# mLSTM stage on one core: statistics in one block, GpSimd powers over four columns, three batches normalised by ScalarE, keys by tokens through transposes

## The edit

All four batches' statistics run ahead of everything else on VectorE, with a column of minus the mean for each. GpSimd's power takes the four columns that the norm needs, and a product beside it makes the shift; the power for the residual comes later. ScalarE normalises batches 0, 1 and 2, GpSimd batch 3. The logarithm is put ahead of the copy of the keys. `ktok` is made by four transposes of `kT` and one copy, the values are projected alone (256 columns), two chunks to a bank, and the banks 6 and 7 are dealt out anew.

```diff
 PE
+            def turn_k(b):
+                pe.wait_ge(k_in.sem, k_in.at(b, 1))
+                for c in range(C):
+                    last = nc.tensor.transpose(k_bank(b)[:, chunk(c)], kT[b % 2][:, chunk(c)], ident[:, :])
+                last.then_inc(kv_t.sem, 1)
-                    last = product(nc, kv_bank(b, c)[:, 0:NKV], cut(yT[b], a, k, chunk(c)), cut(wp, a, k, slice(0, NKV)), k == 0, k == KD - 1)
+            def project_v(b, n):
...
+                for c in (2 * n, 2 * n + 1):
+                    for k in range(KD):
+                        last = product(nc, v_bank(b, n)[:, c % 2 * D:(c % 2 + 1) * D], cut(yT[b], a, k, chunk(c)),
+                                       cut(wp, a, k, Vc), k == 0 and c % 2 == 0, k == KD - 1)
+                last.then_inc(kv_t.sem, 1)
...
             project_k(0)
             project_q(0)
-            for c in range(C):
-                project_kv(0, c)
+            project_v(0, 0)
+            turn_k(0)
+            project_v(0, 1)
...
-                project_kv(b + 1, 0)
                 score(n + 1)
+                turn_k(b + 1)
                 local_state(b, 0)
                 weighted(b, 0)
                 if b:
                     turn_h(b - 1, 1)
-                project_kv(b + 1, 1)
-                project_kv(b + 1, 2)
+                project_v(b + 1, 0)
                 score(n + 2)
                 local_state(b, 1)
                 weighted(b, 1)
+                project_v(b + 1, 1)
                 if b:
                     project_out(b - 1, 1)
-                project_kv(b + 1, 3)
                 output_gate(b + 1, 0)
 ACT
-            splitting.split_high(act, 0, 1)
+            turn_scale(0)
             turn_scale(1)
             act.wait_ge(cols_loaded, 32)
             high_y(0)
+            splitting.split_high(act, 0, 1)
+            turn_scale(2)
             high_y(1)
-            turn_scale(3)
             high_y(2)
...
-            copy_k(0)
             act.wait_ge(dve_rows, Y1)
             nc.scalar.activation(row[3][f, :], row[2][f, :], ACT.Ln).then_inc(act_rows, 1)
+            copy_k(0)
             act.wait_ge(const_ready, CONSTANTS)
             copy_q(0)
-            copy_kv(0, 0)
-            copy_kv(0, 1)
-            copy_kv(0, 2)
+            copy_values(0, 0)
+            copy_keys(0)
+            copy_values(0, 1)
             act.wait_ge(dve_rows, G_ROW)
             nc.scalar.activation(gr[R:2 * R, :], row[5][0:R, :], ACT.Copy).then_inc(act_rows, 1)
-            copy_kv(0, 3)
...
-                copy_kv(b + 1, 0)
+                copy_keys(b + 1)
                 weights(n + 2)
                 evict(b, 0)
...
-                copy_kv(b + 1, 1)
-                copy_kv(b + 1, 2)
+                copy_values(b + 1, 0)
                 weights(n + 3)
                 evict(b, 1)
-                copy_kv(b + 1, 3)
+                copy_values(b + 1, 1)
 POOL
             def roots(b):
                 pool.wait_ge(vars_ready.sem, vars_ready.at(b, 1))
-                nc.gpsimd.tensor_tensor(out=rr[:, b, :, :]..., in0=vv[b % 2][:, :, :]..., in1=g.minus_half[:, 0:2 * C], op=ALU.pow)...
+                nc.gpsimd.tensor_tensor(out=rr[:, b, 1, :], in0=vv[:, 1, b, :], in1=g.minus_half[:, 0:C], op=ALU.pow)...
+                pool.wait_ge(rooted.sem, rooted.at(b, 1))
+                pool.wait_ge(vars_ready.sem, vars_ready.at(b, 2))
+                nc.gpsimd.tensor_tensor(out=shift[:, b, :], in0=minus_mean[:, b, :], in1=rr[:, b, 1, :], op=ALU.mult).then_inc(shifted, 1)
...
-            roots(0)
-            scale_x(0)
-            roots(1)
-            roots(2)
-            scale_x(2)
-            roots(3)
+            for b in range(B):
+                roots(b)
+            scale_x(B - 1)
             for t in v1:
                 nc.gpsimd.memset(t[:, :, :], 1.0).then_inc(CONST.sem, CONST.one())
+            for b in range(B):
+                residual_roots(b)
 DVE
-            statistics(0)
-            statistics(1)
-            shifts(1)
-            statistics(2)
-            splitting.split_low(dve, 0, 1)
+            for b in range(B):
+                statistics(b)
             dve.wait_ge(cols_loaded, 32)
             nc.vector.tensor_scalar(out=gate_bias15[:, :], ...)
             low_y(0)
-            statistics(3)
-            shifts(3)
+            splitting.split_low(dve, 0, 1)
             low_y(1)
             low_y(2)
-            splitting.split_low(dve, 1, PROJECT)
             low_y(3)
-            splitting.split_low(dve, PROJECT)
+            splitting.split_low(dve, 1)
```

More of the change, by code:

```diff
@@ L226, in mlstm_phase @@
     NKV = P + D
-    Kc, Qc, Oc = slice(0, P), slice(NKV, NKV + P), slice(NKV + P, NKV + P + D)
+    Kc, Vc, Qc, Oc = slice(0, P), slice(P, NKV), slice(NKV, NKV + P), slice(NKV + P, NKV + P + D)
     VW = H * V1
@@ L269, in mlstm_phase @@
     st = m("m_st", [P, C, 6])
-    vv, rr, shift = [m(f"m_vv{n}", [P, 2, C]) for n in range(2)], g.roots, m("m_shift", [P, B, C])
+    vv, rr, shift, minus_mean = m("m_vv", [P, 2, B, C]), g.roots, m("m_shift", [P, B, C]), m("m_minus_mean", [P, B, C])
     raw_g = sq[:, 0:2, :].rearrange("p c d -> p (c d)")
@@ L286, in mlstm_phase @@
     NORM = 2 * C + 1
-    norm_steps, vars_ready, rooted, shifted = one("m_norm"), sg("m_vars", 1), sg("m_rooted", 1), one("m_shifted")
+    norm_steps, vars_ready, rooted, shifted = one("m_norm"), sg("m_vars", 2), sg("m_rooted", 1), one("m_shifted")
     y_ready, yT_t, yT_hi, yT_lo, gated = [sg(f"m_y{n}", 1) for n in range(2)], sg("m_yTt", KD), sg("m_yThi", KD), sg("m_yTlo", KD), one("m_gated")
@@ L296, in mlstm_phase @@
     eq_ready, stored, loaded = sg("m_eq", 1), one("m_stored"), [one(f"m_W_loaded{n}") for n in range(RING)]
-    k_t, q_t, kv_t, og_t = sg("m_k_t", 1), sg("m_q_t", 1), sg("m_kv_t", C), sg("m_og_t", 2)
-    k_in, q_in, qt_in, kv_in, og_in = sg("m_k_in", 1), sg("m_q_in", 2), sg("m_qt", 1), sg("m_kv_in", 2 * C), sg("m_og_in", 2)
+    k_t, q_t, kv_t, og_t = sg("m_k_t", 1), sg("m_q_t", 1), sg("m_kv_t", 3), sg("m_og_t", 2)
+    k_in, q_in, qt_in, kv_in, og_in = sg("m_k_in", 1), sg("m_q_in", 2), sg("m_qt", 1), sg("m_kv_in", 3), sg("m_og_in", 2)
+    KEYS, VALUES = (lambda b: 1 if b else 2), (lambda b, n: 3 if n else 2 if b else 1)
     masked, weight, ktil_ready = sg("m_masked", C), sg("m_weight", C), sg("m_ktil", 1)
@@ L310, in mlstm_phase @@
     ends_cols = slice(B * C, B * C + C * R)
[L311 to L316, removed]
+    side = lambda b, n: bank[(6, 7)[(b + 1 + n) % 2]]
+    k_bank = lambda b: side(b, 0) if b else bank[6]
+    q_bank = lambda b: side(b, 1) if b else bank[5]
+    v_bank = lambda b, n: side(b, n) if b else bank[7]
+    og_bank = lambda b, n: side(b, 1) if b else bank[6 + n]
+    hT_bank = lambda b, f: (bank[7], bank[5], bank[6])[f] if b == B - 1 else side(b + 1, f) if f == 0 or b == B - 2 else side(b + 2, 1)
+    out_bank = lambda b, f: (bank[7], bank[4], bank[7])[f] if b == B - 1 else side(b + 1, 0) if f == 0 or b == B - 2 else side(b + 2, 0)
+    assert side(1, 0) is not side(1, 1) and B == 4
     chunks_of = lambda b, f: (0, 2) if f == 0 else (2, 2) if b < B - 1 else (f + 1, 1)
@@ L376, in project_k @@
             def project_k(b):
-                if b:
+                if b >= 2:
                     pe.wait_ge(og_in.sem, og_in.at(b - 1, 2))
+                elif b:
+                    pe.wait_ge(og_in.sem, og_in.at(0, 1))
                 for k in range(KD):
-                    last = product(nc, k_bank[:, :], cut(wp, a, k, Kc), cut(yT[b], a, k), k == 0, k == KD - 1)
+                    last = product(nc, k_bank(b)[:, :], cut(wp, a, k, Kc), cut(yT[b], a, k), k == 0, k == KD - 1)
                 last.then_inc(k_t.sem, 1)
@@ L386, in project_q @@
                 elif b:
-                    pe.wait_ge(og_in.sem, og_in.at(0, 1))
+                    pe.wait_ge(og_in.sem, og_in.at(0, 2))
                 for k in range(KD):
@@ L390, in project_q @@
                 last.then_inc(q_t.sem, 1)
-            def project_kv(b, c):
-                if b == 0:
[L394 to L400, removed]
+            def turn_k(b):
[3 more added lines that the diff above has]
+                last.then_inc(kv_t.sem, 1)
@@ L401, in project_kv @@
+            def project_v(b, n):
+                if b == 0:
+                    if n:
+                        pe.wait_ge(kv_in.sem, kv_in.at(0, VALUES(0, 0)))
+                elif n == 0:
+                    pe.wait_ge(kv_in.sem, kv_in.at(b, KEYS(b)))
+                elif b == 1:
                     pe.wait_ge(q_in.sem, q_in.at(b, 2))
                     pe.wait_ge(qt_in.sem, qt_in.at(b, 1))
-                elif c == 2:
+                else:
                     pe.wait_ge(hT_lo.sem, hT_lo.at(b - 2, 2 * KD))
-                else:
-                    pe.wait_ge(kv_in.sem, kv_in.at(b, 2 * c))
@@ L407, in project_kv @@
-                for k in range(KD):
```

(70 more changed lines are left out.)

## The computation

```python
xn = _layernorm(x, axis=-1)                    # x: 4 batches, 512 tokens, 256 wide
h_in = _rmsnorm(xn, norm1_w)
q = (h_in @ wq).reshape(B, S, H, dqk)...       # 8 heads of 16
k = (h_in @ wk).reshape(B, S, H, dqk)...
v = (h_in @ wv).reshape(B, S, H, dv)...        # 8 heads of 32
o_pre = h_in @ w_og
i_pre = _soft_cap(h_in @ w_ig + b_ig)
f_pre = _soft_cap(h_in @ w_fg + b_fg)
logfg = log_sigmoid(f_pre); Fcum = cumsum(logfg)
Dmat = Fcum[:, None] - Fcum[None, :] + i_pre[None, :]   # causal
m = max(Dmat); C = q k^T / sqrt(dqk) * exp(Dmat - m)
h = C / max(|sum C|, exp(-m)) @ v              # then norm by head, gate, @ w_out
x = x + attention + feed-forward
```

## Baseline

| what | before |
|---|---|
| median of three runs | 755.76 us |
| the profiled execution's own time | 751.22 us |
| its span | 749.5 us |
| PE busy | 700.2 us (93%) |
| DVE busy | 518.4 us (69%) |
| ACT busy | 373.6 us (50%) |
| POOL busy | 140.3 us (19%) |
| PE busy in 0 to 10, 10 to 20, 20 to 30, 30 to 40 us | 0.00, 3.91, 5.93, 9.66 us |
| PE busy from 60 to 140 us | 78.05 of 80 us |
| POOL power of the loop (L797): first one of batch 0, of batch 1 | at 69.08, at 96.55 us |

### One profiled run, no edit

How to read it: one execution, slowest core, us unless ns; L and a number is a source line. 1 busy time by engine, 2 the same in 40 slices (tenths; PEclk the granted TensorE clock), 3 DMA queues, 4 the chain that set the end, 5 groups by cost and what they waited for, 6 DMA issues and landing times. The chain is left out here.

```text
span 749.5 us, 10629 instructions
## 1 busy us (share of the span) xinstructions
PE 700.2 (93%) x4046; PEld 588.8 (79%) x4046; DVE 518.4 (69%) x929; ACT 373.6 (50%) x776; POOL 140.3 (19%) x124
## 2 busy tenths in 40 slices
PE   1799999979989999999999999999898999999997
PEld 1578888868878788887888878887676988888886
DVE  3545565985876466664666646666668898998986
ACT  2478666754754335444354443445546455454541
POOL 7524354430000001000010000100041323303220
PEclk9899999999999999999999999999999999999999
DMA  5048443100000000000000000050000000000000
GB/s 182 0 123 312 132 116 82 65 0 1 1 1 0 1 1 1 1 0 1 1 1 1 0 1 1 1 225 1 1 1 0 1 1 29 1 29 1 1 29 29
DMA packets 21282, 25.78 MB, mean 34 GB/s; under 512 B 976, under 2 KB 19408, under 8 KB 20464
## 3 DMA queue, kind: packets, MB, share of 16 engines
q1 hardware_dynamic: 20576, 23.79, 9.7%
q10 hardware_dynamic: 656, 1.31, 0.5%
HBM read 22.94 MB, written 2.16 MB: 33 GB/s over the span
## 5 line engine op out<-in xcount | busy, mean ns | idle before, releaser
L1133 DVE TENSOR_TENSOR h_raw<-h_s,bank 128x512 f32<-128x512 f32 x104 | 71.5, 688 | 126.8 <-ACT h_s L1123 110.9
L1123 ACT ACTIVATE h_s<-bank 128x512 f32<-128x512 f32 x104 | 62.3, 599 | 170.3 <-PE bank L91 170.2
L1138 DVE TENSOR_TENSOR h_ring_lo<-h_raw,h_ring_hi 128x512 fp32r<-128x512 f32 x104 | 77.0, 741 | 0.1
L1127 ACT ACTIVATE h_ring_hi<-h_raw 128x512 fp32r<-128x512 f32 x104 | 64.9, 624 | 0.5 <-DVE h_raw L1133 0.5
L90 PE MATMUL bank<-fused_lo,h_ring_hi 128*128 128x256 f32 (+1 forms) x224 | 62.6, 280 | 0.0
L2079 ACT ACTIVATE l_s<-bank 128x512 f32<-128x512 f32 x32 | 19.2, 599 | 73.6 <-PE bank L91 73.6
L89 PE MATMUL bank<-l_xT_hi,l_wgu 128*128 128x512 f32 x128 | 52.0, 406 | 3.1 <-DVE l_h L2327 3.0
L89 PE MATMUL bank<-f_yT_hi,mlp_hi 128*128 128x512 f32 x128 | 51.8, 405 | 2.1 <-DVEq L1589 1.2
L90 PE MATMUL bank<-l_xT_lo,l_wgu 128*128 128x512 f32 x128 | 50.9, 398 | 0.0
L91 PE MATMUL bank<-l_xT_hi,l_lo 128*128 128x512 f32 x128 | 50.7, 396 | 0.0
L91 PE MATMUL bank<-f_yT_hi,fused_lo 128*128 128x512 f32 x128 | 50.1, 391 | 0.0
(11 more groups left out here) (336 smaller groups left out, 2019.0 us busy)
## 6 DMA issues: line engine op xcount, KB each, us to landing
m_W<-m_scratch SPq DMA_DIRECT2D x16, 512.0 KB, 6.1
fused_raw<-in_fused SPq DMA_DIRECT2D x1, 3584.0 KB, 16.1
res<-in_x SPq DMA_DIRECT2D x4, 512.0 KB, 6.2
fused_raw<-in_fused SPq DMA_DIRECT2D x2, 1024.0 KB, 8.3
l_raw<-in_layer SPq DMA_DIRECT2D x1, 2048.0 KB, 8.8
out_x<-res SPq DMA_DIRECT2D x16, 128.0 KB, 1.8
l_raw<-in_layer SPq DMA_DIRECT2D x1, 1280.0 KB, 12.9
fused_raw<-in_fused SPq DMA_DIRECT2D x1, 1152.0 KB, 6.5
```

Of the source, the lines that this page charges most:

```text
L1123: self.nc.scalar.activation(self.s[u % 2][r, :], gate[r, :], ACT.Silu).then_inc(self.silu.sem, 1)
L1127: self.nc.scalar.activation(self.unit(i, u)[0], self.product(i, u), ACT.Copy).then_inc(self.hi.sem, 1)
L1133: self.nc.vector.tensor_tensor(out=self.product(i, u), in0=self.s[u % 2][r, :], in1=up[r, :], op=ALU.mult).then_inc(self.hidden.sem, 1)
L1138: self.nc.vector.tensor_tensor(out=lo, in0=self.product(i, u), in1=f32(hi), op=ALU.subtract).then_inc(self.lo.sem, 1)
```

## On the chip

Run time went down by 1.5%.

The changed kernel takes 742.06 us (median of four executions, 738.25 to 746.73) against 755.76 us; the ratio is 0.9848, with a 95% interval of 0.9809 to 0.9887. Its four executions are 738.25, 738.95, 745.17 and 746.73 us, with mean granted TensorE clocks of 0.997, 0.995, 0.988 and 0.983. The profiled one took 738.95 us with a span of 737.0 us; the one before took 751.22 us with a span of 749.5 us. So the profiles differ by 12.5 us in span. The gates' tanh in the table is the first row operation on the gates' projection of all four batches, on which every decay hangs; a power of the loop is the GpSimd instruction for the norm by head.

What follows compares the result with a forecast made beforehand. GpSimd's series of powers and scalings was taken to bound the opening, until just before 35.91 us. From 755.8 us, 7.5 (opening), 0.6 (logarithm) and 1.2 (loop) were taken off: 746.5 us, range 742.0 to 751.0.

Steps and rivals of the forecast that it cites:

- What bounds the opening: Until the gates' last matmul, just before 35.91 us: GpSimd's serial powers (1.67 us or more) and scalings (4.84 us) limit, not TensorE.
- How much the opening gives: Opening: the last gates product ends near 27.5 us in place of 35.9, 8.4 us less, cut to 7.5.
- The cut for VectorE: Opening: gain cut from 8.4 to 7.5 us, as VectorE holds all statistics ahead of its first low part.
- Shorter powers: GpSimd's series in the opening: half of every power is taken out; one over four columns takes about 1.01 us.
- The logarithm ahead of the keys: After the gates: the logarithm no longer waits for the copy of the keys, 0.6 us less.
- Keys by transposes: Loop: 24 products a batch shrink from 384 to 256 columns, less four transposes; 1.2 us counted for three batches.
- The rival, 767 us: Loop: keys' turn behind a score slips copy and weights a chunk, 20.6 us over three batches; slower by over 0.2%: 0.04.

Runs made afterwards that it cites:

- a second session: The changed kernel run once more, nothing changed, six executions for the spread between them: 745.51 us median, ratio 0.9876 to the kernel before.

## Review

### Why the prediction was right in its direction, and too small in one term

The main cause of the outcome: the opening no longer runs at the pace of GpSimd. With the opening changed alone (the statistics in one block, powers over four columns, ScalarE normalising three batches) the kernel took 740.98 us, 10 us less than the 751 us of the kernel before at a like clock (0.995 or more), and the whole change brings 12 us at such a clock.

- **What bounds the opening.** The prediction named GpSimd's series of powers and scalings. Right: with GpSimd normalising batches 0 and 2 again and all else as changed, the gates' tanh started 4.2 us later at like speed of the first gates' products (5.5 us later than in the profile where they ran at full speed), and the time rose by 5.3 to 6.2 us (744.8 to 745.2 us against 739 to 739.5 us at a clock of 0.995).
- **How much the opening gives.** Forecast was a gates' end near 27.5 us in place of 35.9 us, 8.4 us, cut to 7.5 us. Measured, the tanh starts 11.07 us earlier in a profile of the changed kernel in which the first gates' products are 0.23 us apart (full speed), and 9.82 us earlier in one in which they are 0.43 us apart (half speed). This is the step that failed, and it failed in its own sum: 16.6 us for the first batch's gates, three batches at 2 to 2.5 us and a last set of products of 1.6 us make 24 to 26 us, which is what came (15.88 us for the first, then 2.73, 2.72 and 2.03 us to the next ones, and 25.04 us for the tanh); the 27.5 us had no row under it.
- **The cut for VectorE.** Another 0.9 us was taken off as VectorE now holds all statistics ahead of its first low part. The sign was wrong. VectorE was done with them at 13.27 us and went on without idle time with the first low part, whose input had just come, and the block is itself a gain: with batch 3's statistics put behind the first low part GpSimd idled 4.08 us, the tanh started 2.0 us later at like speed of the first products (3.3 us against the profile at full speed), and the time at a clock of 0.995 was 741.3 and 743.5 us. Part of that came by VectorE's own work, as the low part of the gates' weights stood behind the block as well. In the kernel before, 2.28 us of GpSimd's idle time ahead of its third power had this cause. The prediction had read the costs of GpSimd's instructions and not this wait between them.
- **Shorter powers.** A power over four columns took 1.01 to 1.04 us, against 1.65 us over eight, as forecast; but with powers over eight columns put back the tanh started only 0.4 us later. The time of that kernel, 742.5 us at a clock of 0.995, is 3 us above the changed one's, and no run shows why.
- **The logarithm ahead of the keys.** Forecast 0.6 us. From the tanh to the row sum behind the logarithm (the output `m_gr` on VectorE) it was 6.51 us before and 5.87 us after: 0.64 us.
- **Keys by transposes.** Forecast 1.2 us, cut from three times 0.6. From the first to the last power of the loop it was 83.68 us before and 82.71 us after, 0.97 us less. With the opening alone it was 83.68 us again, so this part is that of the keys and values. The first power came 0.5 us nearer to the first weights besides (14.57 us against 15.09, and 15.08 with the opening alone). So logarithm, keys and values together brought 2.0 us, where 1.8 us were forecast.
- **The rival, 767 us.** It held that the copy of the keys behind a score would make the weights slip by a chunk in each batch. It did not: ScalarE copied the keys without idle time and went on with the weights, and from the first power of one batch to that of the next it was 27.86 and 26.91 us, against 27.47 and 27.88 us before, where a slip of a chunk would have added 6.9 us.

ScalarE's timeline of the changed kernel at that place:

```profile
47.52 1.25 ACT L639 ACTIVATE m_q<-bank,odd_even 128x512 f32<-128x512 f32 x2
48.66 0.59 ACT L645 ACTIVATE m_ktok<-bank 128x512 f32<-128x512 f32 x1
49.14 0.99 ACT L667 ACTIVATE m_W<-m_W,m_tg 128x128 f32<-128x128 f32 x3
```

- **The time.** Forecast 746.5 us with 742.0 to 751.0 us; measured 742.06 us, inside by 0.06 us. That is luck: no execution took about 742 us. The median lies midway between two executions at 738.25 and 738.95 us, below the range, and two at 745.17 and 746.73 us, in it. The forecast gain was 9.3 us; the median shows 13.7 us, the profiles 12.5 us, and a second session with more executions 7.4 us (752.87 to 745.51 us). The three differ because executions at half clock and at full clock mix. The kernel before spans 5 us by this, the changed one 8 us. The fairest number for what the change does is that at a like clock: about 12 us where both kernels have 0.995 or more, about 10 us where both have 0.983 to 0.988 (745.2 to 746.7 us against 755.6 to 756.3 us). The prediction started from 755.8 us, a time of the lower clock, and had no term for the clock at all.

That a half clock costs unequally can be read from the two kernels. Before, the granted clock was 0.58 from 24 to 32 us, and the span of that execution, 749.5 us, was no longer than those at 0.997 (749.0 to 749.6 us): TensorE was idle there for 2.46 of the 8 us, as it waited for GpSimd's scalings and for VectorE's low part. That nothing was lost there is a comparison of two sorts of executions and not a run of its own. In the changed kernel it was 0.57 from 40 to 44 us and from 50 to 58 us in the profile of 745.40 us, where VectorE waited 4.10 us for a score in place of 0.95 us, and that cost 4.5 us. This is the view by stretches of the kernel before:

```profile
24.00:32.00 8.00, 5.54 (x19) 4.48 (x20) 3.74 (x7) 4.70 (x8) 4.67 (x4) 0.58 0.00 0
```

### What to carry to other kernels

Where one engine works through a series for the others, list its idle times in the series beside its instructions, and ask what stands ahead of the work that each waits for; here GpSimd had stood idle for 2.28 us behind one order of VectorE's list, longer powers moved the first row operation by 0.4 us only, and taking GpSimd's sets of scalings from two among its powers to one behind them brought 4 to 6 us. When a timeline is rebuilt, take the end from its sum and put the doubt in the range. Sort executions by their granted clock before a few microseconds are ascribed to a change: the same kernel took 738.3 and 746.7 us.

### What the runs showed of the hardware

**The same scaling on three engines.** Subtract and multiply, or scale and bias, over 128x256 fp32 took 1.22 us on GpSimd, 0.59 us on ScalarE (0.52 us in a row of four) and 0.41 us on VectorE (the residual's norm in the loop). The Trainium skill, page "GPSIMD Engine Reference", section "Engine selection", has operations of one input run at roughly the line rate on GpSimd; this row, with two scalars by partition, shows three times VectorE's time.

**GpSimd slows when VectorE reads two inputs from SBUF.** This is the group of the normalised x in the changed kernel (least, median and greatest duration in ns):

```profile
L624 ACT ACTIVATE m_ys<-res,m_shift,roots x12: 584/590/601, 8.4 to 15.9; 128x256 f32<-128x256 f32 x12
L793 POOL TENSOR_SCALAR m_ys<-res,moment,roots x4: 1222/1228/2307, 14.5 to 19.2; 128x256 f32<-128x256 f32 x4
```

One of the four took 2.31 us; VectorE's subtraction for the gates' low weights, 1.23 us with two inputs from SBUF, started at 14.60 us, within it. A power over four columns took 2.05 us in place of 1.01 us in the kernel with batch 3's statistics put later, and one over eight 2.54 us in place of 1.66 us in the kernel before, each beside the same subtraction. The Trainium skill, page "GPSIMD Engine Reference", section "Specifications", says that GpSimd's SBUF interfaces are shared with VectorE, with contention for instructions with two SBUF inputs; the trace agrees, and the delay is about 1 us each time.

**Half speed that the granted clock doesn't show.** Of the seven profiles with a changed opening five have the first gates' products, of 512 columns, 0.43 us apart, and two 0.23 us; the changed kernel itself showed either in its two. In its execution of 745.40 us the granted clock reads 1.00 from 16 to 20 us while the products are 0.43 us apart; with batch 3's statistics put later it reads 0.67 there at the same spacing. The spacing of the matmuls is the surer sign. The Trainium skill, page "TensorE: Matmul & The Clock Gate", section "What's actually happening", says that the number of matmuls that run slowly at a kernel's start varies between runs of the same kernel; the two profiles agree, with 1.25 us between them at the gates' tanh.
